# The first batch's context tiles: two transposes moved ahead of the attention, and low-part subtractions moved from GpSimd to VectorE

### Which function is being tuned?

```python
def _L0_xattn_ref(xq, xkv, Wq, Wkv, Wout, bout):      # xq: layer norm of x (16, 64, 512); xkv: context (16, 1601, 512)
    q = (xq @ Wq.T).reshape(B, SQ, NUM_HEADS, HEAD_DIM)            # 16 heads of 32
    kv = (xkv @ Wkv.T).reshape(B, SKV, 2, NUM_HEADS, HEAD_DIM)
    k, v = (kv[:, :, 0], kv[:, :, 1])
    att = jax.nn.softmax(jnp.einsum('bxhd,byhd->bhxy', q, k) * scale, axis=-1)
    x = jnp.einsum('bhxy,byhd->bxhd', att, v).reshape(B, SQ, H)
    return x @ Wout.T + bout
...
x = x + _L0_xattn_ref(_layernorm(x, axis=-1), ctx_1024, ...)
x = x + _L0_attn_ref(...)     # a scan over products of 2x2 matrices
x = x + _L0_ffn_ref(...)      # eight experts, one for each token
```

### What was edited?

In `setup`, VectorE does the flips of tiles 0 and 1 between two of the late query evictions (L282), for which `cT` and its semaphore move to the object that holds the ring. In `attention`, VectorE does the subtractions of the first batch's 13 tiles, in places of its own list of steps; GpSimd's loops for them are gone, and it subtracts from the second batch on as before. GpSimd's query preparations follow its query loads directly.

```diff
--- before.py
+++ after.py
@@ -43,12 +43,13 @@
 TURNS = [[0, 2, 2, 2], [3, 2, 2, 0]]
 FIRST_TURNS = [3, 3, 4, 0]
 FIRST = len(CHUNKS[0])
+FIRST_FLIPS = 2
 
 PE_STEPS = [("scores", 0), ("mix", 0), ("keys", 0), ("probs", 0), ("keys", 1), ("probs", 1), ("probs", 2), ("values", 0), ("probs", 3), ("values", 1)]
 ACT_STEPS = [("exp", 0), ("products", 0), ("exp", 1), ("exp", 2), ("turn", 0), ("keys", 0), ("turn", 1), ("exp", 3), ("high", 0),
              ("keys", 1), ("turn", 2), ("high", 1), ("high", 2), ("values", 0), ("turn", 3), ("high", 3), ("values", 1)]
-DVE_STEPS = [("max", 0), ("max", 1), ("max", 2), ("max", 3), ("flip", 0), ("flip", 1), ("keys", 0), ("flip", 2), ("low", 0), ("keys", 1),
-             ("flip", 3), ("low", 1), ("low", 2), ("values", 0), ("low", 3), ("values", 1)]
+DVE_STEPS = [("max", 0), ("max", 1), ("max", 2), ("max", 3), ("flip", 0), ("flip", 1), ("keys", 0), ("turn", 0), ("flip", 2), ("low", 0), ("keys", 1),
+             ("turn", 1), ("flip", 3), ("low", 1), ("low", 2), ("turn", 2), ("values", 0), ("turn", 3), ("low", 3), ("values", 1)]
 
 
 TURNED = [(0, t) for t in range(FIRST)]
@@ -90,6 +91,8 @@
         self.ring = [ctx.enter_context(nc.sbuf_tensor(f"ring{i}", [P, D], F32)) for i in range(RING)]
         self.ctx_in = [ctx.enter_context(nc.semaphore(f"ctx_in{i}")) for i in range(RING)]
         self.landed = []
+        self.cT = ctx.enter_context(nc.sbuf_tensor("cT", [P, 2, DC, P], F32))
+        self.flipped = ctx.enter_context(nc.semaphore("flipped"))
 
     def load(self, sp, b, i):
         place, n = self.loads % RING, TOKENS[i]
@@ -106,6 +109,12 @@
                 parts += 1
         self.landed.append(before + 16 * parts)
         self.loads += 1
+
+    def flip(self, dve, n):
+        blocks = -(-TOKENS[TURNED[n][1]] // BLOCK)
+        dve.wait_ge(self.ctx_in[n % RING], self.landed[n])
+        dve.transpose(self.cT[:, n % 2, :, 0:blocks * BLOCK].rearrange("p c (n t) -> p n c t", n=blocks),
+                      self.ring[n % RING][:, 0:blocks * P].rearrange("p (n i c) -> p n c i", n=blocks, c=DC)).then_inc(self.flipped, 1)
 
 
 def setup(nc, wkv_hi, wkv_lo, ident, places, x, Wq, Wkv, q_dram, disp):
@@ -277,6 +286,8 @@
                 if k == 2:
                     for i in range(X0 + 4, V0):
                         low(i)
+                if 2 * G - 3 <= k < 2 * G - 3 + FIRST_FLIPS:
+                    places.flip(dve, k - (2 * G - 3))
                 dve.wait_ge(q_done, k + 1)
                 n, g = divmod(k, G)
                 dve.tensor_scalar(qT[:, g, n * 512:(n + 1) * 512], ps[4 + k % 4][:, :], float(HD) ** -0.5, None, ALU.mult).then_inc(qT_done, 1)
@@ -296,7 +307,7 @@
         ring, ctx_in = places.ring, places.ctx_in
         cT_hi = sb("cT_hi", [P, DC, NTILE * P], F32R)
         cT_lo = sb("cT_lo", [P, DC, NTILE * P], F32R)
-        cT = sb("cT", [P, 2, DC, P])
+        cT = places.cT
         k2 = sb("k2", [P, PERIODS * SBANKS, KEYS], F32R)
         v2 = sb("v2", [P, NTILE, H, 2, HD], F32R)
         e = sb("e", [P, SKV])
@@ -316,7 +327,7 @@
         av_ps = ctx.enter_context(nc.psum_tensor("av_ps", [P, 512], F32))
 
         filled, high_done, low_done = sem("filled"), sem("high_done"), sem("low_done")
-        flipped, cT_hi_done, cT_lo_done = sem("flipped"), sem("cT_hi_done"), sem("cT_lo_done")
+        flipped, cT_hi_done, cT_lo_done = places.flipped, sem("cT_hi_done"), sem("cT_lo_done")
         zeroed, q_in, qb_done = sem("zeroed"), [sem("q_in0"), sem("q_in1")], sem("qb_done")
         s_done, mx_done, neg_done, exp_done = sem("s_done"), sem("mx_done"), sem("neg_done"), sem("exp_done")
         et_done, e_hi_done, e_lo_done = sem("et_done"), sem("e_hi_done"), sem("e_lo_done")
@@ -391,6 +402,7 @@
 
             def turned(n):
 
+                pool.wait_ge(cT_lo_done, n)
                 pool.wait_ge(cT_hi_done, n + 1)
                 pool.tensor_tensor(turned_at(cT_lo, n), flipped_at(n), turned_at(cT_hi, n).bitcast(F32), ALU.subtract).then_inc(cT_lo_done, 1)
                 pool.wait_ge(cT_lo_done, n + 1)
@@ -416,17 +428,13 @@
             pool.wait_ge(zeroed, 2)
             load_q(0)
             load_q(1)
-            for n in range(FIRST):
-                turned(n)
             for gp in range(QRING - 1):
                 queries(gp)
-            pool.wait_ge(qb_done, 8 * (QRING - 1))
-            for i in range(PERIODS):
-                for n in turned_in(0, i):
-                    turned(n)
             for gp in range(ALL_PAIRS):
                 if gp:
                     pool.wait_ge(o_done, gp)
+                else:
+                    pool.wait_ge(qb_done, 8 * (QRING - 1))
                 for n in turned_in(gp // PERIODS + 1, gp % PERIODS):
                     turned(n)
                 if gp + QRING - 1 < ALL_PAIRS:
@@ -665,13 +673,13 @@
         def _(dve):
             def flip(n):
 
-                b, t = TURNED[n]
-                blocks = -(-TOKENS[t] // BLOCK)
-                dve.wait_ge(places.ctx_in[n % RING], places.landed[n])
                 if n >= 2:
                     dve.wait_ge(cT_lo_done, n - 1)
-                dve.transpose(cT[:, n % 2, :, 0:blocks * BLOCK].rearrange("p c (n t) -> p n c t", n=blocks),
-                              ring[n % RING][:, 0:blocks * P].rearrange("p (n i c) -> p n c i", n=blocks, c=DC)).then_inc(flipped, 1)
+                places.flip(dve, n)
+
+            def turned(n):
+                dve.wait_ge(cT_hi_done, n + 1)
+                dve.tensor_tensor(turned_at(cT_lo, n), flipped_at(n), turned_at(cT_hi, n).bitcast(F32), ALU.subtract).then_inc(cT_lo_done, 1)
 
             def keys(s, i, k):
                 dve.wait_ge(high_done, before("keys", s, i, k) + 1)
@@ -707,13 +715,17 @@
                 dve.reciprocal(inv[:, :].rearrange("p (u k) -> p k u", u=2), den[:, :].rearrange("p (k u) -> p k u", u=2)).then_inc(inv_done, 1)
 
             for n in range(FIRST):
-                flip(n)
+                if n + 1 >= FIRST_FLIPS and n + 1 < FIRST:
+                    flip(n + 1)
+                turned(n)
             for s in range(2 * B):
                 for i in range(PERIODS):
                     turns, gp = list(turned_in(s, i)), PERIODS * (s - 1) + i
                     for what, k in DVE_STEPS:
                         if what == "flip" and k < len(turns):
                             flip(turns[k])
+                        elif what == "turn" and k < len(turns) and not s:
+                            turned(turns[k])
                         elif what == "keys":
                             keys(s, i, k)
                         elif what == "values":
```

### What did one profiled run look like?

How to read it: one execution, slowest core, us unless ns; L and a number is a source line. 1 busy time by engine, 2 the same in 40 slices (tenths; PEclk the granted TensorE clock), 3 DMA queues, 4 the chain that set the end, 5 groups by cost and what they waited for, 6 DMA issues and landing times. The chain is left out here.

```text
span 2316.6 us, 40982 instructions
## 1 busy us (share of the span) xinstructions
PE 2164.9 (93%) x15292; PEld 2092.3 (90%) x15292; DVE 1377.7 (59%) x2655; ACT 1197.5 (52%) x3158; POOL 805.1 (35%) x1623
## 2 busy tenths in 40 slices
PE   5899999999999999999999999999999584599995
PEld 4899999999999999999999999999998362599995
DVE  5576767676676667676767666676765378100002
ACT  2466656666666666666666566666656230111111
POOL 2443434343433343343434343334332365100001
PEclk9999999999999999999999999999999797799997
DMA  6111111111111111111111111111100520577773
GB/s 204 49 40 35 45 26 46 32 37 33 35 40 28 43 31 46 31 49 26 42 35 37 31 38 40 29 40 33 46 11 1 173 100 0 194 251 242 254 248 103
DMA packets 183864, 163.52 MB, mean 71 GB/s; under 512 B 25009, under 2 KB 138225, under 8 KB 183537
## 3 DMA queue, kind: packets, MB, share of 16 engines
q1 hardware_dynamic: 177520, 149.87, 20.9%
q0 software_dynamic: 6144, 11.02, 2.2%
HBM read 145.02 MB, written 15.79 MB: 69 GB/s over the span
## 5 line engine op out<-in xcount | busy, mean ns | idle before, releaser
L679 DVE TENSOR_TENSOR k<-proj,k 64x384 fp32r<-64x384 f32 (+1 forms) x512 | 293.2, 573 | 347.3 <-ACT k L601 343.2
L455 PE MATMUL proj<-wkv_hi,cT_hi 128*128 128x256 f32 (+1 forms) x1664 | 489.9, 294 | 0.0
L614 ACT ACTIVATE e<-s_ps,neg_max 128x384 f32<-128x384 f32 (+1 forms) x512 | 303.0, 594 | 355.9 <-DVE neg_max L693 349.6
L456 PE MATMUL proj<-wkv_lo,cT_hi 128*128 128x256 f32 (+1 forms) x1664 | 469.5, 282 | 0.0
L457 PE MATMUL proj<-wkv_hi,cT_lo 128*128 128x256 f32 (+1 forms) x1664 | 469.4, 282 | 0.0
L455 PE MATMUL proj<-cT_hi,wkv_hi 128*128 128x384 f32 (+1 forms) x1024 | 364.3, 356 | 17.1 <-POOL cT_lo L395 17.1
L457 PE MATMUL proj<-cT_hi,wkv_lo 128*128 128x384 f32 (+1 forms) x1024 | 355.3, 347 | 0.0
L456 PE MATMUL proj<-cT_lo,wkv_hi 128*128 128x384 f32 (+1 forms) x1024 | 353.8, 346 | 0.0
L395 POOL TENSOR_TENSOR cT_lo<-cT,cT_hi 128x512 fp32r<-128x512 f32 (+1 forms) x208 | 259.7, 1249 | 181.1 <-ACT cT_hi L596 179.2
L441 POOL TENSOR_TENSOR o<-av 128x64 f32<-128x64 f32 x128 | 41.1, 321 | 798.9 <-ACT av L625 766.6
L698 DVE TENSOR_TENSOR e<-s_ps,e 128x384 fp32r<-128x384 f32 x620 | 287.7, 497 | 50.3 <-ACT e L631 44.9
(11 more groups left out here) (177 smaller groups left out, 3539.2 us busy)
## 6 DMA issues: line engine op xcount, KB each, us to landing
w<-in_L_ffn_W_dram SPq DMA_DIRECT2D x64, 1024.0 KB, 7.6
ring<-in_ctx_dram SPq DMA_DIRECT2D x768, 64.0 KB
q<-q_dram POOLq DMA_DIRECT2D x128, 32.0 KB, 2.4
o_dram<-o SPq DMA_DIRECT2D x64, 64.0 KB, 1.7
ob<-o_dram SPq DMA_DIRECT2D x16, 256.0 KB, 4.1
disp<-zeros SPq DMA_DIRECT2D x1, 2560.0 KB, 10.1
xin<-disp SPq DMA_DIRECT2D x8, 320.0 KB, 6.7
eout<-y POOLq DMA_DIRECT2D x8, 320.0 KB, 3.1
```

The lines of the kernel that those rows point to most:

```text
L455: pe.matmul(out, w_hi, m_hi, start=first, stop=False)
L456: pe.matmul(out, w_hi, m_lo, start=False, stop=False)
L614: act.activation(e[:, S_AT[j]:S_AT[j] + SBN[j]], s_ps[:, j, 0:SBN[j]], ACT.Exp, bias=neg_max[:, gp % 2:gp % 2 + 1], accum_out=den4[:, b % ...
L679: ins = dve.tensor_tensor(keys_to(s, i, k, sub, 1), keys_out(s, i, k, sub), keys_to(s, i, k, sub, 0).bitcast(F32), ALU.subtract)
```

### What were the times without the change?

| | |
|---|---|
| time, median of 3 | 2320.64 us (2318.83 to 2320.87) |
| the profiled execution's own time | 2318.37 us |
| its span in the profile | 2316.6 us |
| mean granted TensorE clock | 0.971 |
| TensorE busy | 2164.9 us (93%) |
| VectorE busy | 1377.7 us (59%) |
| ScalarE busy | 1197.5 us (52%) |
| GpSimd busy | 805.1 us (35%) |
| low-part subtractions on GpSimd (L395), 208 | 259.7 us, 1249 ns each |
| flips on VectorE (L673), 208 | 215.7 us, 1071 ns each |
| time of the first projection matmul | 59.39 us from the span's start |

### What happened to the run time?

The kernel needs nearly the same time, 0.34% less.

The kernel with the change takes 2312.87 us (median; 2311.43 to 2313.34) against 2320.58 us for the kernel before, timed beside it: a ratio of 0.9966, 95% interval 0.9956 to 0.9976. That is 7.7 us less, inside the range and 1.7 us above the forecast of 2311.2 us.

What follows compares the result with a forecast made beforehand. TensorE was taken to bound the kernel nearly everywhere, except at the attention's head, where it waits for GpSimd's low parts. Terms: 7.0 + 3.4 + 1.2 - 2.2 = 9.4 us less, forecast 2311.2 us, range 2306.5 to 2316.

Steps and rivals of the forecast that it cites:

- the first wait: TensorE's 12.86 us before its first matmul at the attention's head: a chain of about 3.9 us starts it 7.0 us earlier.
- The second wait: TensorE's 3.40 us before the second chunk, waiting for low parts from GpSimd: should nearly vanish, 3.4 us won.
- its slow clock: Five microseconds after the wait before the second chunk, at mean granted clock 0.77: 1.2 us to be won back.
- New waits: VectorE's ten more subtractions, 6.2 us, in three tile-turning periods: 2.2 us returns as TensorE waits, chiefly before the last chunk.
- The strongest case on the other side: VectorE's in-order queue limits the first batch: 10 x 1.25 us return against 7.0 won, 2326 us; slower given 0.03.

### Why was the prediction right, and the one term that it left out?

**The main cause.** In the kernel before, the low parts of the first batch's context tiles (what is left of a tile after its rounded high part) stood in GpSimd's queue behind work that nobody needed yet: the zeroing, 5 us of query loads, and then 9.3 us of query preparations between the third and the fourth tile. GpSimd's timeline before shows the loads, and the preparations from the first to the last ahead of the fourth tile's subtraction:

```profile
49.80 4.96 POOL L389 DMA_DIRECT2D q<-q_dram  x8 [0.31 <-POOL qb_lo L415]
...
59.42 1.48 POOL L407 TENSOR_TENSOR qb_hi<-q,qb_hi 32x64 fp32r<-32x64 f32 x4
...
67.22 1.48 POOL L412 TENSOR_TENSOR qb_lo<-q,qb_hi 32x64 fp32r<-32x64 f32 x4
68.78 2.65 POOL L395 TENSOR_TENSOR cT_lo<-cT,cT_hi 128x512 fp32r<-128x512 f32 x2
```

TensorE waited 17.1 us for the low parts in three places: 12.86 us before its first projection, 3.40 us before the second chunk of tiles and 0.84 us before the last. With the change it waits 8.6 us. That the place in the queue was the main cause, and not GpSimd's speed, was shown by leaving all subtractions on GpSimd, with the first three ahead of the zeroing and the query loads and the other ten ahead of the query preparations: that took 2312.46 us, where the change took 2312.87 us and the kernel before 2320.0 to 2320.6 us. Moving the work to VectorE was one way of getting it out of that queue. The speed was worth 1.2 us at the first wait (8.45 us with the subtractions first on GpSimd, 7.22 us with them on VectorE, both without early flips), but VectorE's longer list of work gave it back before the last chunk.

**The first wait was sized right.** The prediction added up the steps from the setup's end to the third tile's low part (copy to the high part, subtract, transpose the third tile, copy, subtract, and handovers) to 3.9 us and said that the first projection would start 7.0 us earlier. The wait fell from 12.86 to 5.91 us, by 6.95 us. It priced a subtraction on VectorE at 0.62 us, a quarter of a group of four that took 2.48 us; the thirteen took 0.69 us in the median, which is too little to move the sum.

**The early flips do nothing by themselves.** The prediction named both parts of the change, the transposes of the first two tiles moved into the setup (the early flips) and the subtractions moved to VectorE, as steps of one chain and did not split the gain. Run with the early flips alone the kernel took 2320.44 us (ratio 1.0001): VectorE's transpose of the third tile then waited 7.86 us for GpSimd. Run with VectorE's subtractions alone it took 2313.19 us, with a first wait of 7.22 instead of 5.91 us. So in the trace the flips are worth 1.3 us, and only once the subtraction no longer waits; in the timed medians 0.3 us of that is seen, which is less than the measurement resolves.

**The second wait went, with its slow clock.** The prediction let the 3.40 us before the second chunk vanish, and 1.2 us of low granted clock behind them. That wait is gone, and from that chunk's first matmul to the last chunk's, waits left out, TensorE took 17.4 us instead of 18.7 us, 1.3 us less.

**New waits came near their estimate.** The prediction let 2.2 us come back, chiefly before the last chunk, from VectorE's longer queue. It was 0.38 us before the third chunk and 2.34 us before the last, which needs four tiles, where 0.84 us had been, which the prediction did not name: 1.9 us more. The place was argued; the size of 2.2 us was an estimate without a sum behind it, and its closeness is partly luck.

**The term left out is the clock behind the new wait.** The prediction counted a slow clock for the wait that goes and none for the wait that comes. Behind the 2.34 us the granted clock fell: 0.66 in the window from 85 to 90 us, and matmuls of 450 columns took 0.58 us where they had taken 0.37 us. From the last chunk's first matmul to the first matmul of the scores it took 12.25 us instead of 10.73 us, 1.5 us more. The first chunk, too, ran 0.4 us longer (11.1 against 10.7 us) at the head of the attention; that is scatter as far as the profiles show, since over the six of them it took 10.7 to 11.4 us, and 10.7 us again with four tiles turned in the first period, behind the same first wait of 5.91 us. The sum then reads 6.95 + 3.4 + 1.3 - 1.9 - 1.5 - 0.4 = 7.9 us, which is what the trace shows up to the first score and near the 7.7 us of the medians; the forecast was 9.4 us. That this term is a matter of the clock was borne out by spreading the waits: with four tiles turned in the first period and three in the third, TensorE waited 8.3 instead of 8.6 us in all, the clock stayed full behind the last wait, and from the last chunk to the first score it took 10.7 us again. That kernel took 2309.79 us; its first score came 2.3 us earlier than with the change, counted from the setup, of which 1.5 us are this term.

**The strongest case on the other side did not come.** It was that VectorE's queue would become the limit, so that all ten further subtractions would come back, each with a handover, and the kernel would take 2326 us. VectorE was nearly full from 60 to 85 us (4.2 to 4.9 us in each window of 5), but TensorE needed only the low parts of a chunk by the chunk's start, so 2.7 us of waits and the 1.5 us of slow clock behind the last one were what was left of it.

The Trainium skill says in GPSIMD Engine Reference, section 8 (Key points), that for elementwise work VectorE is about twice as fast. The trace agrees: the same subtraction took 1.25 us on average on GpSimd and 0.68 us on VectorE. The run with only GpSimd's order changed, 2312.46 us, shows that this ratio was not what the time hung on.

### What carries over to other kernels?

When a slow helper engine releases the critical one, look first at what stands ahead of the work in its queue, and whether that is needed yet; an order of steps may be worth as much as a faster engine. Preparing an input earlier gains nothing while the next step still waits elsewhere. When a wait is moved, count the slow clock behind the new one as well as that behind the old one, and try whether the same waiting, spread over several short waits, leaves the clock up, as it did here.

### What did the runs show of the hardware?

TensorE's clock did not follow the length of the wait alone. It fell to the 1.2 GHz level behind waits of 3.40 us (before), 2.34 us (the change) and 2.30 us (VectorE's subtractions alone, where the window from 85 to 90 us ran at 0.73), and stayed at 2.4 GHz behind one of 2.62 us (the two early flips alone: matmuls of 384 columns at 0.33 to 0.34 us) and one of 1.49 us (four tiles in the first period). From one profile of each kernel it stays open what decides it for a wait of some 2.5 us; a fall cost 1.3 to 1.5 us.

GpSimd's small additions in its query preparations, 0.31 us each, stretched while VectorE subtracted: groups of four took 1.82 and 2.16 us where they took 1.47 to 1.49 us with the subtractions on GpSimd itself, and the longest single one 0.66 us. The Trainium skill says in SBUF — State Buffer, section "SBUF: two separate sides", that VectorE and GpSimd share a port pair which one of them holds for a whole instruction when VectorE reads two inputs from SBUF. The trace agrees as far as it goes: the stretched groups overlap such subtractions, of about 0.7 us each. Here it cost nothing, since the first queries were ready 27 us before the first score.
